# Local attention: the projections as three fp32r products, the sum of squares as two, and the expert weights loaded at their own stages

**Trace summary.** One profiled execution on the slowest core, in us unless ns is written; L12 is line 12 of the kernel. 1 busy time (PEld: TensorE's weight loads), 2 busy tenths in 40 slices (PEclk: granted clock), 3 DMA queues, 4 the chain that ended last, 5 costly groups with the idle time before them and its releaser, 6 DMA issues. The chain is left out here.

```text
span 3538.9 us, 52319 instructions
## 1 busy us (share of the span) xinstructions
PE 2995.7 (85%) x17824; PEld 2121.3 (60%) x17824; DVE 2119.6 (60%) x4028; ACT 1684.3 (48%) x4002; POOL 1137.1 (32%) x882
## 2 busy tenths in 40 slices
PE   7897998898677775999899799888599899894998
PEld 5895665565223322777666566567387567673876
DVE  5784564564668865555555456466555477675544
ACT  4445665665433433455565566544345432232544
POOL 1222322232134332555432232233165400000655
PEclk8998999999877777999999999999699999996999
DMA  4000000000000000000100000000000000000000
GB/s 188 2 2 1 1 2 1 1 1 1 0 0 0 0 0 0 1 0 0 72 2 1 1 1 2 1 2 0 1 1 0 0 1 1 1 1 1 1 0 12
DMA packets 1947, 26.83 MB, mean 8 GB/s; under 512 B 321, under 2 KB 321, under 8 KB 961
## 3 DMA queue, kind: packets, MB, share of 16 engines
q1 hardware_dynamic: 1728, 24.01, 1.6%
HBM read 22.96 MB, written 1.05 MB: 7 GB/s over the span
## 5 line engine op out<-in xcount | busy, mean ns | idle before, releaser
L420 POOL TENSOR_TENSOR e_hr<-e_hidden,e_hh 128x512 fp32r<-128x512 f32 x392 | 505.7, 1291 | 387.4 <-ACT e_hh L384 387.2
L895 ACT ACTIVATE t_probs<-t_sc,t_negmax 128x128 f32<-128x128 f32 (+3 forms) x640 | 262.8, 417 | 439.5 <-DVE t_negmax L994 438.2
L434 DVE TENSOR_TENSOR e_acted<-e_acted,e_share 128x512 f32<-128x512 f32 x304 | 209.0, 688 | 358.9 <-PE e_share L357 319.1
L1385 POOL TENSOR_TENSOR l_turnedby<-l_turnedby,l_straight 128x512 f32<-128x512 f32 x128 | 200.2, 1564 | 564.4 <-DVE l_turnedby L1432 564.4
L398 ACT ACTIVATE e_acted<-e_gate 128x512 f32<-128x512 f32 x328 | 196.1, 598 | 388.7 <-PE e_gate L261 388.6
L412 POOL TENSOR_TENSOR e_wr<-w_experts,e_wh 128x384 fp32r<-128x384 f32 (+1 forms) x66 | 80.4, 1218 | 605.5 <-ACT e_wh L377 605.5
L442 DVE TENSOR_TENSOR e_hidden<-e_acted,e_up 128x512 f32<-128x512 f32 x328 | 225.4, 687 | 68.5 <-PE e_up L261 52.6
L994 DVE TENSOR_REDUCE t_negmax<-t_sc 128x1 f32<-128x128 f32 (+3 forms) x640 | 208.8, 351 | 94.3 <-PE t_sc L770 71.1
L1638 POOL TENSOR_TENSOR m_hc<-m_state,m_c 128x1024 f32<-128x1024 f32 x64 | 158.8, 2484 | 294.3 <-DVE m_state L1701 287.6
L384 ACT ACTIVATE e_hh<-e_hidden 128x512 fp32r<-128x512 f32 x392 | 244.7, 624 | 16.7 <-DVE e_hidden L442 12.2
L811 PE MATMUL t_op<-t_v,t_turned 128*128 128x64 f32 (+2 forms) x1792 | 217.9, 242 | 17.9 <-DVE t_turned L1007 17.2
(11 more groups left out here) (271 smaller groups left out, 7324.7 us busy)
## 6 DMA issues: line engine op xcount, KB each, us to landing
w_experts<-w_h_dram SPq DMA_DIRECT2D x1, 6208.0 KB, 17.4
w_experts<-w_e_dram SPq DMA_DIRECT2D x1, 6144.0 KB, 36.4
w_f<-w_f_dram SPq DMA_DIRECT2D x1, 3213.0 KB, 16.0
w_d<-w_d_dram SPq DMA_DIRECT2D x1, 2568.5 KB, 22.4
X<-x_dram SPq DMA_DIRECT2D x1, 1024.0 KB, 6.5
out_dram<-X SPq DMA_DIRECT2D x1, 1024.0 KB, 3.8
w_k<-w_k_dram SPq DMA_DIRECT2D x1, 842.5 KB, 4.4
w_a<-w_a_dram SPq DMA_DIRECT2D x1, 838.0 KB, 9.1
```

Source lines behind the costliest of these rows:

```text
L420: pool.tensor_tensor(hid_rest[:, n % 3, :], hidden[:, n % 2, :], hid_high[:, n % 3, :].bitcast(F32), ALU.subtract)\
L434: dve.tensor_tensor(acted[:, n % 2, :], acted[:, n % 2, :], share_ps[:, :], ALU.mult)\
L895: last = act.activation(probs[0:rows, h % 3, at:at + w], sc[0:rows, h % 2, at:at + w], ACT.Exp, bias=neg_max[0:rows, h, n:n + 1], accum_ou ...
L1385: pool.tensor_tensor(turned_by[:, u % 2, :], turned_by[:, u % 2, :], straight[:, u % 2, :], ALU.add)\
```

**Starting point.**

| what | before |
|---|---|
| time, median of 3 runs | 3544.82 us (3544.22 to 3547.17) |
| profiled execution: its own time, span | 3540.7 us, 3538.9 us |
| busy share: PE, DVE, ACT, POOL | 85%, 60%, 48%, 32% |
| 500 to 520 us, in the first local stage: PE, DVE, ACT, POOL busy | 18.74, 11.68, 11.93, 5.96 us of 20 |
| granted TensorE clock in that stretch | 1.00 |
| `l_proj`, `l_rot`: fp32 matmul records of 128x256 | 512 each, median 379 ns |
| GpSimd's subtraction of a 128x512 fp32r half, in the feed-forward stages | 1291 ns mean |
| DMA share of the 16 engines, after the first slice of the span | 0 to 1 tenth |

**Computes.**

```python
def _layer(x, wqkv, qs, ksc, wo, lg, lb, w1, b1, w2, b2):
    h = shift_token(x)
    qkv = h @ wqkv
    q, k, v = jnp.split(qkv, 3, axis=-1)
    to_heads = lambda t: t.reshape(b, n, HEADS, DIM_HEAD).transpose(0, 2, 1, 3)
    q, k, v = (to_heads(q), to_heads(k), to_heads(v))
    q = l2norm(q) * qs
    k = l2norm(k) * ksc
    q, k = rotary_xpos(q, k)
    o = local_attention(q, k, v)
    ...
    x = x + o @ wo
```

**Modification.** Inputs and weights of a local stage are split once, at its start, into a rounded fp32r part (ScalarE) and the rest (VectorE). Each fp32 projection becomes three fp32r products. The square of a projection is written twice by ScalarE, as fp32 and as fp32r; GpSimd subtracts the two, and the sum of squares becomes two fp32r products. The release of VectorE's cosine product (`squared`) now follows the second square. The expert weights are no longer loaded at the program's start but at the start of the scan layer, and the second set at the start of the window attention.

```diff
-        xs = net.sbuf("l_x", [P, SEQS, LEN], ctx=ctx)
-        swapped = net.sbuf("l_swapped", [P, 2 * inner], ctx=ctx)
+        x_high = net.sbuf("l_xh", [P, SEQS, LEN], F32R, ctx=ctx)
+        x_rest = net.sbuf("l_xr", [P, SEQS, LEN], F32R, ctx=ctx)
+        w_high = net.sbuf("l_wh", [P, 5 * inner], F32R, ctx=ctx)
+        w_rest = net.sbuf("l_wr", [P, 5 * inner], F32R, ctx=ctx)
+        sq_high = net.sbuf("l_sqhigh", [P, 2, 2 * LEN], F32R, ctx=ctx)
+        sq_rest = net.sbuf("l_sqrest", [P, 2, 2 * LEN], F32R, ctx=ctx)
+        both_pairs = net.sbuf("l_pairs", [P, P], F32R, ctx=ctx)
...
+                def three(out, w, wr, m, mr):
+                    pe.matmul(out, w, m, start=True, stop=False)
+                    pe.matmul(out, w, mr, start=False, stop=False)
+                    return pe.matmul(out, wr, m, start=False, stop=True)
+
                 def sum_squares(u):
-                    pe.wait_ge(s.squared, u + 1)
+                    pe.wait_ge(s.sq_split, u + 1)
                     if u >= 1:
                         pe.wait_ge(s.clamped, u)
-                    pe.matmul(ss_ps[:, :], net.w("k", "pairs"), sq[:, u % 2, :], start=True, stop=True)\
+                    pe.matmul(ss_ps[:, :], both_pairs[:, :], sq_high[:, u % 2, :], start=True, stop=False)
+                    pe.matmul(ss_ps[:, :], both_pairs[:, :], sq_rest[:, u % 2, :], start=False, stop=True)\
                       .then_inc(s.ss_ready, 1)
...
                 def project(u):
                     r, c = u // pairs, u % pairs
                     if c == 0:
-                        pe.wait_ge(s.x_ready, r // 2 + 1)
-                        pe.wait_ge(s.shifted, r // 2 + 1)
-                    if u >= 1:
+                        pe.wait_ge(s.x_rest, r // 2 + 1)
+                    if u == 0:
+                        pe.wait_ge(s.w_rest, 1)
+                    else:
                         pe.wait_ge(s.cos_ready, u)
                     for n in range(2):
-                        done = pe.matmul(proj_ps[:, n, :], weights[:, n * inner + c * P:n * inner + (c + 1) * P],
-                                         xs[:, r, :], start=True, stop=True)
+                        of = slice(n * inner + c * P, n * inner + (c + 1) * P)
+                        done = three(proj_ps[:, n, :], w_high[:, of], w_rest[:, of], x_high[:, r, :], x_rest[:, r, :])
                     done.then_inc(s.proj_ready, 1)
 
                 def rotate(u):
                     r, c = u // pairs, u % pairs
                     if u == 0:
-                        pe.wait_ge(s.weights_ready, 2)
+                        pe.wait_ge(s.w_rest, 3)
                     else:
                         pe.wait_ge(s.sin_ready, u)
                     for n in range(2):
-                        done = pe.matmul(rot_ps[:, n, :], swapped[:, n * inner + c * P:n * inner + (c + 1) * P],
-                                         xs[:, r, :], start=True, stop=True)
+                        of = slice((3 + n) * inner + c * P, (3 + n) * inner + (c + 1) * P)
+                        done = three(rot_ps[:, n, :], w_high[:, of], w_rest[:, of], x_high[:, r, :], x_rest[:, r, :])
                     done.then_inc(s.rot_ready, 1)
...
                 def project_v(r, n):
                     side(("v", r, n))
-                    pe.matmul(side_ps[:, :], xs[:, r, n * P:(n + 1) * P], weights[:, 2 * inner:3 * inner],
-                              start=True, stop=True).then_inc(s.side_ready, 1)
+                    if r == n == 0:
+                        pe.wait_ge(s.w_rest, 4)
+                    of, v = slice(n * P, (n + 1) * P), slice(2 * inner, 3 * inner)
+                    three(side_ps[:, :], x_high[:, r, of], x_rest[:, r, of], w_high[:, v], w_rest[:, v])\
+                        .then_inc(s.side_ready, 1)
...
-                def shift(m):
-                    for r in (2 * m, 2 * m + 1):
-                        done = act.activation(xs[64:P, r, 1:LEN], x[64:P, r * LEN:(r + 1) * LEN - 1], ACT.Copy)
-                    done.then_inc(s.shifted, 1)
-
-                def swap():
-                    of = weights[:, 0:2 * inner].rearrange("p (h b d) -> p h b d", b=2, d=dim // 2)
-                    to = swapped[:, :].rearrange("p (h b d) -> p h b d", b=2, d=dim // 2)
+                def split_x(m):
+                    two = slice(2 * m, 2 * m + 2)
+                    of = x[:, 2 * m * LEN:2 * (m + 1) * LEN].rearrange("p (r t) -> p r t", r=2)
+                    act.activation(x_high[0:64, two, :], of[0:64, :, :], ACT.Copy)
+                    act.activation(x_high[64:P, two, 1:LEN], of[64:P, :, 0:LEN - 1], ACT.Copy)
+                    act.activation(x_high[64:P, two, 0:1], of[64:P, :, 0:1], ACT.Copy, scale=0.0).then_inc(s.x_high, 1)
+
...
+                def split_w():
+                    act.activation(w_high[:, 0:2 * inner], weights[:, 0:2 * inner], ACT.Copy).then_inc(s.w_high, 1)
                     for b in range(2):
-                        act.activation(to[:, :, b, :], of[:, :, 1 - b, :], ACT.Copy).then_inc(s.weights_ready, 1)
+                        act.activation(swapped(w_high, 3)[:, :, b, :], swapped(weights, 0)[:, :, 1 - b, :], ACT.Copy)\
+                           .then_inc(s.w_high, 1)
+                    act.activation(w_high[:, 2 * inner:3 * inner], weights[:, 2 * inner:3 * inner], ACT.Copy)\
+                       .then_inc(s.w_high, 1)
...
-                    act.activation(sq[:, u % 2, :], proj_ps[:, :, :].rearrange("p a t -> p (a t)"), ACT.Square)\
-                       .then_inc(s.squared, 1)
+                    both = proj_ps[:, :, :].rearrange("p a t -> p (a t)")
+                    act.activation(sq[:, u % 2, :], both, ACT.Square)
+                    act.activation(sq_high[:, u % 2, :], both, ACT.Square).then_inc(s.squared, 1)
...
-                shift(0)
-                swap()
+                split_x(0)
+                split_w()
                 for m in range(1, SEQS // 2):
-                    shift(m)
+                    split_x(m)
...
+                def split_squares(u):
+                    pool.wait_ge(s.squared, u + 1)
+                    if u >= 2:
+                        pool.wait_ge(s.ss_ready, u - 1)
+                    pool.tensor_tensor(sq_rest[:, u % 2, :], sq[:, u % 2, :], sq_high[:, u % 2, :].bitcast(F32),
+                                       ALU.subtract).then_inc(s.sq_split, 1)
...
+                        split_squares(t)
                         add(t)
...
-                for m in range(SEQS // 2):
-                    two = xs[:, 2 * m:2 * m + 2, :].rearrange("p r t -> p (r t)")
-                    dve.tensor_copy(two[0:64, :], x[0:64, 2 * m * LEN:2 * (m + 1) * LEN])
-                    dve.memset(xs[64:P, 2 * m:2 * m + 2, 0:1], 0.0).then_inc(s.x_ready, 1)
-                    if m == 0:
-                        for n, name in enumerate(("q", "k")):
-                            dve.tensor_scalar(cos[:, n, :], net.w("k", name + "cos"), gains[name], None, ALU.mult)
-                            done = dve.tensor_scalar(sin[:, n, :], net.w("k", name + "sin"), gains[name + "r"], None,
-                                                     ALU.mult)
-                        order.step(done)
+                def split_x(m):
+                    two = slice(2 * m, 2 * m + 2)
+                    of = x[:, 2 * m * LEN:2 * (m + 1) * LEN].rearrange("p (r t) -> p r t", r=2)
+                    dve.wait_ge(s.x_high, m + 1)
+                    dve.tensor_tensor(x_rest[0:64, two, :], of[0:64, :, :], x_high[0:64, two, :].bitcast(F32),
+                                      ALU.subtract)
+                    dve.tensor_scalar(x_rest[64:P, two, 0:1], of[64:P, :, 0:1], 0.0, None, ALU.mult)
+                    dve.tensor_tensor(x_rest[64:P, two, 1:LEN], of[64:P, :, 0:LEN - 1],
+                                      x_high[64:P, two, 1:LEN].bitcast(F32), ALU.subtract).then_inc(s.x_rest, 1)
+
+                def rest_of_weights(to, high, of, n):
+                    dve.wait_ge(s.w_high, n)
+                    dve.tensor_tensor(to, of, high.bitcast(F32), ALU.subtract).then_inc(s.w_rest, 1)
+
+                dve.tensor_copy(both_pairs[:, :], net.w("k", "pairs"))
+                for n, name in enumerate(("q", "k")):
+                    dve.tensor_scalar(cos[:, n, :], net.w("k", name + "cos"), gains[name], None, ALU.mult)
+                    done = dve.tensor_scalar(sin[:, n, :], net.w("k", name + "sin"), gains[name + "r"], None, ALU.mult)
+                order.step(done)
+                split_x(0)
+                rest_of_weights(w_rest[:, 0:2 * inner], w_high[:, 0:2 * inner], weights[:, 0:2 * inner], 1)
+                for b in range(2):
+                    rest_of_weights(swapped(w_rest, 3)[:, :, b, :], swapped(w_high, 3)[:, :, b, :],
+                                    swapped(weights, 0)[:, :, 1 - b, :], 2 + b)
+                rest_of_weights(w_rest[:, 2 * inner:3 * inner], w_high[:, 2 * inner:3 * inner],
```

(38 more changed lines are left out.)

**Forecast.** The prediction took the closed loop of ScalarE and VectorE, not TensorE, to bound plain turns. It added +32 us for turns and +20 us for stage starts, together about +50 us: 3592 us, range 3560 to 3622.

**Effect.** Change in run time: +2.4%.

The kernel after the change took 3629.21 us (median of 4 runs, 3627.85 to 3631.12) against 3544.52 us: a ratio of 1.0239, 95% interval 1.0222 to 1.0257, so 84.7 us slower, outside the predicted range and on the side that was forecast. The profiled execution took 3629.43 us with a span of 3627.6 us. TensorE's busy time fell from 2995.7 to 2951.5 us, and that of ScalarE and GpSimd rose from 1684.3 to 1760.3 and from 1137.1 to 1302.4 us.

The account below looks back on a forecast made before the run.

Parts of the forecast that it names:

- the side that was forecast: Whole kernel: slower, chance 0.81, against 0.15 for faster and 0.04 for within 0.2%.
- the second square: Local-stage turn: a second Square ahead of VectorE's release adds 0.47 to 0.6 us per turn, about 2.1 us in four.
- closed loop: Plain turn: VectorE waits 2.01 us for ScalarE's square, ScalarE 2.07 us for VectorE's clamp; neither rests on TensorE.
- the subtraction: Local-stage turn: GpSimd's subtraction, some 1.3 us, ends about when the clamp wants its sum; 0.1 us added per turn.
- faster products shorten no plain turn: Plain turns of the local stages: shorter matmuls by themselves save nothing, since neither wait rests on TensorE.
- The other way out: Local stages: TensorE sets the pace, some 0.8 us saved a turn over 128 turns less starts, about 3460 us; faster 0.15.
- The size of the turn: Local stages: about +1 us in four turns, from 25.88 us before; 32 such groups give +32 us.
- 1 us back from the faster products: Long turn with the residual add: faster value projection and sum give back about 1 us, estimated from a 1.80 us wait.
- the slip in the sum: Four turns: terms of 2.1 us, 0.1 us per turn and about 1 us back were summed to about +1 us.
- the 32 us: All local-stage turns: about +1 us in four turns, times 32 such groups.
- the starts: Four local-stage starts: splits ahead of the first square on both engines delay the first cosine product about 5 us; +20 us.
- the rest was put at nothing: Outside the turns and stage starts: no term but the later loads, said to land during the scan and cost nothing.

**Why the direction was right and the size too small.**

**The main cause is the second square.** The prediction read the local stage's turn as a closed loop: ScalarE squares the projection, VectorE makes three products, scales and clamps, and the clamp releases ScalarE. VectorE's first product, which reads the same PSUM buffer as the square, waits for the square's semaphore. The change put a second Square of 128x512 on that loop, and the plain turn went from 5.73 to 6.22 us. With the sums of squares put back alone the plain turn was 5.73 us again and the kernel took 3558.7 us in place of 3629.2; with the new sums alone, on the old projections, it was 6.22 us and 3592.2 us. Three more runs single out the square among the parts of the sum. With GpSimd's subtraction left out for all but two units of a stage, the turn stayed at 6.23 us and the kernel took 3622.0 us. With VectorE released behind the first square, and the subtraction kept, the wait for the square fell back from 2.50 to 1.99 us, but the subtraction now held up VectorE's third product (1.31 us in place of 0.68): the turn was 6.36 us and the kernel took 3635.7 us. With both, the turn was 5.74 us and the kernel took 3562.4 us, though ScalarE still wrote the second part of the squares (as a copy of 0.63 us) and TensorE still made both products.

**That faster products shorten no plain turn: nearly right.** With the new projections and the old sums the plain turn was 5.73 us, as in the kernel before. Of each four turns the long one, which holds the residual add, gained (8.01 against 8.49 us), and so did the one behind it (5.74 against 5.93), on which the prediction had not counted. In all the turns of that run took 22.6 us less than before and its stage starts 23.4 us more: by themselves the faster projections about paid for their splits. The other way out, that TensorE sets the pace and the time falls to about 3460 us, is refuted by this: TensorE's busy share of over 90% in these stages was that of an engine near its limit, but not at the end of the waits.

**The size of the turn: near, and in good part by luck.** For four turns the prediction had 2.1 us for the second square, 0.4 us for the subtraction and 1 us back from the faster products; that makes +1.5, but it went on with +1, and so with +32 us in all. Four regular turns went from 25.88 to 26.65 us, +0.77. The faster projections alone gave back 0.67 us (25.88 to 25.21), and the new sums then cost 1.44 us: 0.48 to 0.49 in each of three turns and nothing in the long one (8.01 to 7.97). The subtraction cost a plain turn nothing (6.23 us with it left out). So the prediction had put both the cost and the give-back too high, and these and the slip in the sum offset each other. With TensorE kept busy by filler matmuls, the stretch from the first to the last cosine product of the four stages was 805.3 - 773.0 = 32.3 us longer than before. That this meets the 32 us is luck too: 5.9 us of it lie in the first three turns of the stages, which the prediction did not count apart and where the clock was still below 1.00 even with the fillers.

**What failed first: the TensorE clock was taken as constant.** The sum used durations of a stretch at a granted clock of 1.00, and never asked what a less busy TensorE does to its clock. Behind the third turn of a stage, twelve turns of the four stages took 6.8 to 7.2 us in place of 6.2; their mean granted clock was 0.75 or 0.76, because of a stretch at the lower of its two levels, 1.2 GHz, and in all others it was 1.00. The first and third turn of every stage had 0.50 to 0.76 (before, the first had 0.83 to 0.96 and the others 1.00). With filler matmuls in the idle stretches these twelve slow turns were gone and the kernel took 3610.1 us, which the predicted range holds. Within the turns the fillers took off 15.0 us: that is the price of the low clock there, and the largest single miss. The fillers gave back 19.1 us in all; what the other 4 are is not shown, and the stage starts took 12.63 us with them as without. The Trainium skill ("TensorE: Matmul & The Clock Gate", section "A second HAM failure mode: psum-queue depth-cycling") tells of a kernel whose TensorE idles briefly and often between groups of matmuls, so that its clock swings between its two levels; the trace after and the filler run agree. Ahead of the fall in the turn of 7.19 us TensorE had waited 1.80 us for the subtraction. Plain turns at 1.00 had such a wait too, so why the fall strikes one turn and not the next is open. With the sums put back no turn left 1.00, and with the new sums alone one turn behind the third did, so most of this loss appears only with both halves of the change.

**What failed second: the starts.** They were put at +5 us each, +20 us; they measured 12.63 - 5.80 = +6.83 us each, +27.3. With the sums of squares put back a start took 11.66 us, so the splits cost 5.9, and the rest is one instruction of 64x2 elements that took 1.14 us in place of 0.17 while GpSimd subtracted. That the splits stand ahead on both engines was right, but VectorE's are done later: the first cosine product follows the splits of the later inputs there, 2.2 us behind the second square.

**What failed third: the rest was put at nothing.** The ends of the stages are 4.5 us longer, and 9.6 us lie outside them. Of these, 2.9 us lie ahead of the first local stage, where the mean granted clock from 310 us to the stage's start was 0.90 against 0.97 before. How much is the later loads with their waits stays open: the six other changed kernels run the same program outside the local stages, and in their profiles that part was 2.3 to 14.9 us longer than before, and the ends 3.2 us longer to 0.3 us shorter, so scatter between executions is as large as these terms. The terms of the profiled difference are then 32.3 + 15.0 + 27.3 + 4.5 + 9.6 = 88.7 us, against the forecast's 32 + 20 and nothing for the others.

**What to carry to other kernels.**

Splitting a product's operands for cheaper passes on TensorE pays only if the splits stay off the loop that sets the turn: find the loop from the waits, and ask on which engine and ahead of which release the new instruction stands. When work is taken from TensorE, ask what its clock does in the new gaps. When a wait is taken away, ask which two instructions now run at the same time: here releasing VectorE behind the first square took 0.5 us off its wait, and GpSimd's subtraction then lengthened one of its products by 0.6 us.

**What the runs showed of the hardware.**

GpSimd and VectorE held each other up. VectorE's norm product, with both inputs in SBUF, took 0.68 us when GpSimd's subtraction had 0.11 us still to go, and 1.31 us when it had 0.76 us to go; the product then ended 0.55 us behind the subtraction. The other way round, at the four stage starts, where VectorE's split of an input was already under way, the subtraction took 1.38 to 1.40 us in place of 1.26 to 1.29. VectorE's products with one input in PSUM took 0.68 to 0.69 us whatever GpSimd did. The Trainium skill ("SBUF — State Buffer", section "Who interferes with whom") says that a VectorE instruction with two SBUF inputs contends with a GpSimd instruction that reads SBUF, that the port pair which they share is an exclusive lock, and that the order of issue decides who is blocked. The 1.31 us agree with that, but for the last 0.1 us of the recorded overlap, which cost nothing in either case.

ScalarE's second square of a 128x512 buffer was recorded with 0.61 us but added only about 0.49 us to the loop, since it starts 0.47 us behind the first: on this chain, the spacing of like instructions was the price, not the duration of one.
